# First attention: two PSUM banks for scores and three for transposed arguments, in place of three and two

### Which function is being tuned?

```python
xn = _layernorm(x, axis=-1)                       # x: (16, 256, 128)
qkv = xn @ W_w.T + W_b                            # 16 heads of 8
attn = jnp.einsum('bhqd,bhkd->bhqk', q, k) / jnp.sqrt(jnp.float32(d))
attn = jnp.where(causal[None, None], -jnp.inf, attn) + bias[None]
w = jax.nn.softmax(attn, axis=-1)
o = jnp.einsum('bhqk,bhkd->bhqd', w, v)           # then projection, residual, layernorm
s = ...
g = _silu(_L0_ffn_ref(xn, ...))                   # 8 experts, the best one per token
x = x + s * g                                     # then the second layer of the same form
```

### What does the change do?

One of the three score banks becomes a third bank for transposed arguments. The scores go round two banks, and a score waits for the maxima of the score two before it; the turns go round three banks, and a turn waits for ScalarE's reading of the turn three before it. The third `p_s` bank keeps its place and its uses ahead of and behind the attention.

```diff
-    quads, args, banks = H // QUAD, 3, 3
+    quads, args, banks, turns = H // QUAD, 3, 2, 3
...
-        p_s = [ps(f"p_s{r}") for r in range(banks)]
+        p_s = [ps(f"p_s{r}") for r in range(3)]
         p_t = [ps(f"p_t{r}") for r in range(2)]
+        p_turned = p_t + [p_s[banks]]
...
-            wait_if(pe, s["prob_ok"], n - 1)
-            r, bank = m % args, p_t[n % 2]
+            wait_if(pe, s["prob_ok"], n - turns + 1)
+            r, bank = m % args, p_turned[n % turns]
...
             if x == EXP_FIRST:
-                act.activation(prob[m % 2][x], p_t[n % 2][:, 0:S + P], ACT.Copy).then_inc(s["prob_ok"], 1)
+                act.activation(prob[m % 2][x], p_turned[n % turns][:, 0:S + P], ACT.Copy).then_inc(s["prob_ok"], 1)
             else:
-                act.activation(prob[m % 2][x], p_t[n % 2][:, 0:S + P], ACT.Exp).then_inc(s["prob_ok"], 1)
+                act.activation(prob[m % 2][x], p_turned[n % turns][:, 0:S + P], ACT.Exp).then_inc(s["prob_ok"], 1)
```

### Where does the old version spend its time?

The page is one execution under the profiler, slowest core; times in us unless marked ns, Lnnn a source line. Parts: engine busy times, 40 slices in busy tenths (PEclk is TensorE's granted clock), DMA queues, the critical chain, the costliest instruction groups (busy, mean ns, idle before and its releaser), DMA issues.

```text
span 718.2 us, 15463 instructions
## 1 busy us (share of the span) xinstructions
PE 621.4 (87%) x4794; PEld 516.0 (72%) x4794; DVE 447.6 (62%) x1820; ACT 373.8 (52%) x905; POOL 470.9 (66%) x591
## 2 busy tenths in 40 slices
PE   4797899999999999899997189998994999999720
PEld 3585677777777777689997178787993999999610
DVE  6537988888888887554443555647771333333796
ACT  6634577777777777744443373323554333333331
POOL 8534578989889889645556563475774566666444
PEclk9569999999999999999999558999998999999965
DMA  8562544464445447147875300521112578773434
GB/s 257 152 181 103 172 146 137 141 182 147 149 136 161 136 148 246 55 141 229 239 233 169 109 13 0 166 90 40 57 54 87 168 242 233 243 239 95 139 118 117
DMA packets 68737, 105.44 MB, mean 147 GB/s; under 512 B 9584, under 2 KB 45936, under 8 KB 68656
## 3 DMA queue, kind: packets, MB, share of 16 engines
q1 hardware_dynamic: 58016, 77.84, 36.5%
q0 software_dynamic: 7616, 17.32, 6.8%
q10 hardware_dynamic: 3024, 9.29, 3.5%
HBM read 69.43 MB, written 34.98 MB: 145 GB/s over the span
## 4 chain that ended last, share of the span: by engine, by line
PE 67%; POOL 11%; DVE 10%; issue 6%; DMA 3%; ACT 2%; SPq 0%; ACTq 0%; DVEq 0%; POOLq 0%
PE a_p_s L1542 7%; POOL slots L1445 6%; PE a_p_t L630 6%; PE a_p_s L617 4%; PE a_p_s L707 4%; PE a_p_o L645 4%; PE a_p_t L631 3%; PE a_p_t L632 3%; PE a_p_t L722 3%; PE a_p_o L722 3%; PE a_p_misc L1554 3%; PE a_p_t L1542 2%; PE a_p_qk L1554 2%; PE a_p_o L649 2%; PE a_p_s L1506 2%
## 5 line engine op out<-in xcount | busy, mean ns | idle before, releaser
L1452 POOL DMA_INDIRECT tok<-a_e_ws,a_stacks x70 | 67.1, 958 | 43.5 <-DVE a_e_ws L1763 32.5
L954 DVE CUSTOM_DVE_ANT_0 a_high<-a_p_s,f_shared 128x256 f32<-128x256 f32 x168 | 70.2, 418 | 30.0 <-PE a_p_s L618 28.9
L1445 POOL DMA_INDIRECT slots<-k_xn,k_pos x64 | 64.6, 1010 | 30.1 <-issue 15.7
L862 ACT ACTIVATE a_prob_more<-a_p_t 128x384 f32<-128x384 f32 x128 | 61.8, 498 | 32.9 <-PE a_p_t L632 32.7
L1756 DVE TENSOR_TENSOR a_e_ws<-a_p_s,a_e_ws 128x512 f32<-128x512 f32 x39 | 27.0, 692 | 81.2 <-ACT a_e_ws L1669 81.2
L617 PE MATMUL a_p_s<-a_stacks 72*128 72x256 bf16 x256 | 73.3, 288 | 3.8 <-DVE a_top L954 2.4
L1229 POOL TENSOR_TENSOR a_high<-a_high,a_top 128x768 f32<-128x768 f32 x42 | 61.6, 1467 | 20.3 <-DVE a_top L954 17.3
L1275 POOL DMA_INDIRECT tok<-a_fill,a_e_ids x46 | 44.3, 964 | 42.8 <-DVE a_fill L1160 33.8
L1542 PE MATMUL a_p_s<-a_fill,a_stacks 128*128 128x256 f32 x236 | 58.7, 386 | 0.0
L618 PE MATMUL a_p_s<-a_stacks 72*128 72x128 bf16 x256 | 57.8, 226 | 0.0
L630 PE MATMUL a_p_t<-k_ident,a_low 128*128 128x128 f32 x168 | 49.7, 296 | 2.1 <-ACT a_prob_more L860 0.5
(11 more groups left out here) (294 smaller groups left out, 1900.4 us busy)
## 6 DMA issues: line engine op xcount, KB each, us to landing
a_stacks<-parts SPq DMA_DIRECT2D x64, 288.0 KB
a_stacks<-in_W SPq DMA_DIRECT2D x39, 384.0 KB, 3.5
a_e_ws<-in_W SPq DMA_DIRECT2D x23, 514.0 KB
slots<-a_fill ACTq DMA_DIRECT2D x21, 432.0 KB, 5.3
parts<-a_part SPq DMA_DIRECT2D x32, 192.0 KB
a_stacks<-slots SPq DMA_DIRECT2D x35, 144.0 KB, 3.3
a_fill<-slots SPq DMA_DIRECT2D x27, 144.0 KB, 2.3
k_x<-in_x SPq DMA_DIRECT2D x8, 256.0 KB, 4.0
```

What stands on the lines that cost most here:

```text
L862: act.activation(prob[m % 2][x], p_t[n % 2][:, 0:S + P], ACT.Exp).then_inc(s["prob_ok"], 1)
L954: dve.tensor_tensor_reduce(out=out[:, x, :], in0=p_s[n % banks][:, cols], in1=bias_q[:, h, at], scale=1.0, scalar=-3.0e38, op0=ALU.add, op ...
L1445: pool.indirect_dma_start(D["slots1"], bass.IndirectOffsetOnAxis(ap=R.pos[n][:, t:t + 1], axis=0), R.xn[:, t, :], None).then_inc(done, 16)
L1452: pool.indirect_dma_start(D["tok1"], bass.IndirectOffsetOnAxis(ap=x_in[r][:, k, P:P + 1].bitcast(I32), axis=0), y_out[r][:, k, :], None).t ...
```

### How long did it take before?

| | |
|---|---|
| time, median of 3 runs | 721.54 us (719.96 to 722.44) |
| profiled execution: its time, its span | 719.96 us, 718.2 us |
| PE busy | 621.4 us (87%) |
| DVE busy | 447.6 us (62%) |
| ACT busy | 373.8 us (52%) |
| POOL busy | 470.9 us (66%) |
| 200 to 300 us: PE, DVE, ACT, POOL busy | 97.39, 79.15, 75.51, 87.84 us |
| granted TensorE clock, 100 to 390 us | 1.00 |

### What was expected?

TensorE, in strict order, was taken to set the first attention's pace: 2.3 us lost against 1.5 gained per batch element, x 15 = 12 us, less a quarter, adds 9 to 721.5: 730.5 us, 720.5 to 743 in 8 cases of 10.

### Did it help?

The edit cost 2.1% of the run time.

The changed kernel takes 734.71 us (median of 9 runs, 734.04 to 737.44) against 719.57 us for the kernel before in the same comparison: ratio 1.0214, 95% interval 1.0193 to 1.0235. It is slower by 15.1 us. The profiled execution took 736.82 us with a span of 735.1 us, 16.9 us more than the span before.

What follows compares the result with a forecast made beforehand.

Steps and rivals of the forecast that it cites:

- The removed waits: First attention, turns waiting for ScalarE: 22.0 us idle over 96 turns, up to 1.5 us per batch element gained with three banks.
- The prediction's other side: VectorE catches up during other matmuls between groups, most of the 22.0 us returns, near 712 us; faster by over 0.3%: 0.14.
- The added waits, third group: Group whose first maximum is followed by the normalisation: fourth score 0.8 us late with the hand-over, waiting for the second head's maximum.
- The added waits, second group: Group after the residual's: fourth score would start 1.1 us late, the third score's delay within it, waiting for VectorE's maxima.
- The added waits, the other two groups: Remaining two groups of a batch element: scores waiting for VectorE's maxima lose about 0.2 us in each group.
- The quarter taken off: A quarter off the 12 us, for waits on VectorE already there (10.4 us) and idle time to catch up, leaving 9 us.
- The sum: Per batch element 2.3 us lost against 1.5 us gained; 0.8 x 15 = 12 us, less a quarter: 9 us slower.

### Why was the prediction right, and which of its terms were mis-sized?

The prediction said 730.5 us, 9 us slower, with a range of 720.5 to 743; measured were 734.71 us, 15.1 us slower. The direction was right, and so was what costs the time, scores that wait for VectorE's maxima; its sum came out about 6 us short. What it said of the other half, that a third turn bank is what ends the turns' waits, the runs do not bear out.

**The main cause.** The kernel is slower because TensorE may write only two score banks ahead of VectorE's row maximum instead of three. With two score banks and still only two turn banks the kernel took 737.71 us against 719.06 us, 18.7 us more; the third bank for the turns, put beside it, took only about 3 us off. From a score's start it takes 1.18 us until its bank is free, and more where other work of VectorE lies between two maxima, while TensorE returns after 1.0 us. With VectorE's normalisation and layer norm moved one head later, and not one instruction less, the changed kernel took 717.91 us, 2.5 us less than the kernel before beside it (720.41 us), where it had taken 15.1 us more; the same moves with three score banks changed nothing (720.87 against 720.41 us).

Per batch element the scores came 2.49 us later. Of this, 0.72 us is due to the normalisation and 0.51 us to the layer norm, which the moves took away; 0.72 us, 0.18 in each group, is the 1.18 us against 1.0; the rest, 0.36 us in the first group, where VectorE's residual stands between the maxima, and some 0.2 us in the second, is put down to VectorE's order of work alone, which no run moved there.

**The removed waits.** The prediction took 22.0 us of idle time ahead of the turns as what the third turn bank could give back, 1.5 us per batch element. These waits did go: 1.3 us are left. But two things were off in it. By the starts of the instructions they had held TensorE for 1.17 us per element, not 1.5: this is the largest of the mis-sized terms, 5 us over 15 elements. The idle time of the weight loads, 0.23 us per wait, is more than the 0.17 us by which such a turn started late. And the third bank has little to do with their going: with two score banks and two turn banks they are 2.1 us too. A score that comes 0.18 us late gives ScalarE the 0.16 us that the next turn would have waited. The prediction's other side, faster at 712 us, rested on these 22.0 us coming back; what the third turn bank was worth beside two score banks was 3 us by the medians, whose runs overlap, and 1.5 us by the batch elements.

**The added waits, third group.** The prediction had the fourth score 0.8 us late, because the normalisation stands between the first two maxima. By the starts of the instructions its gap behind the third turn grew by 0.75 us, from 0.35 to 1.10; the third score, which the prediction left out here, lost 0.18 us besides. Moving the normalisation one head later took the fourth score's delay away (its gap is 0.38 us then), and the changed kernel went from 734.71 to 724.77 us. On the fourth score this step was right.

**The added waits, second group.** It had the third and fourth score 1.1 us late together. They are later by 0.37 and 0.44 us, 0.8 us: three tenths of a microsecond too much.

**The added waits, the other two groups.** It gave them about 0.2 us each, with no row behind it. The fourth group did lose 0.2 us, but the first lost 0.54 us (0.18 on the third score, 0.36 on the fourth): three tenths too little.

These two errors belong together. The prediction read the second group's delay off the old timeline, in which three banks let the scores run ahead of VectorE, so that it enters that group late: the first maximum ends 1.73 us after its score starts. In the changed kernel the scores of the first group are already held, and that maximum ends 1.34 us after its score. Some 0.3 us were booked in the second group and arose in the first. So the two errors cancel, which is no merit of the 0.2 us that had no row. Over the four groups 2.3 us per element were forecast and 2.49 us measured, 3 us too little over 15 elements.

**The quarter taken off.** The prediction made 0.8 x 15 = 12 us of it and took a quarter off, 3 us or 0.2 us per element, for waits that fall on waits already there and for idle time in which VectorE could catch up. No row gave this share. In the gaps between groups 0.16 us per element did come back, 0.12 of it behind the second group, ahead of the turning of the output, so its size was near; what ended that wait was not looked into. In the rings themselves idle time of VectorE did not help: in the fourth group it had been idle for 1.91 us until the score came, and the third score was late all the same, since it cannot reduce scores that are not there yet.

**The sum.** Measured are 2.49 - 1.17 - 0.16 = 1.16 us per element, where the prediction had 2.3 - 1.5 - 0.2 = 0.6. Times 15 that is 17 us against 9; the difference of the two profiled spans is 16.9 us, and that of the medians 15.1 us. All three terms missed in the same direction: 5 us from the removed waits, 3 us from the added ones, less than 1 us from the quarter.

On what bears on all this, the Trainium skill says in "Perfetto Trace Analysis", section "Matmuls", that independent matmul groups should rotate through different PSUM banks so that the reading of one overlaps the next group's matmuls. The runs here agree, and add that the number in each rotation counts, and not alike: three against two score banks was 18.7 us, beside two turn banks, and three against two turn banks about 3 us, beside two score banks. In "PSUM — Partial Sum Buffer", section "Specifications (TRN2)", it gives eight banks per partition; this attention's tensors take all eight, so three banks for both were not to be had without giving up another use, and what they would bring was not tried.

### What carries over to other kernels?

A ring of buffers between two engines has a turn-round time: from the writer's start, over the hand-over and the reader's work, to the bank being free (1.18 us here), plus whatever the reader does between two reads. Compare it with the writer's step times the number of banks (0.5 us x 2) before a bank is taken away, and go through every place where the reader has other work. When a ring must be short, put the reader's other work behind the read that the writer waits for next, which took the changed kernel from 734.71 to 717.91 us here; and when an engine in strict order waits in two rings in turn, do not count both waits in full: here late scores took up nearly all of the turns' waits. Test each bank on its own. Delays read off the old timeline hold the backlog that the old number of banks allowed, and fall in other places once a bank is gone.

### What did the runs show of the hardware that was not expected?

The matmul rows alone hide these waits, as matmul ends are modelled: the turn waits of the kernel before, 22.0 us of idle weight loads, hardly show in the idle time of the turns' matmul rows (2.1 and 1.5 us, from 60 to 390 us). The starts of the instructions and the idle time of the weight loads show them.

Nothing in the banks or the clock itself was unusual. The hand-over from VectorE's last instruction to TensorE's next matmul was 0.05 to 0.06 us, from TensorE's score to VectorE 0.48 us after the score's start, and the granted clock stayed at 1.00 between 100 and 300 us in both kernels, although TensorE's busy share fell from 97% to 91%.
